# A fused adaLN block with top-2 experts on one Trainium2 core: products stored by goal rows, weights on ScalarE, the half sum on ScalarE

## The chip, the cores and the metric

The kernel runs on one core of a Trainium2 chip. The metric is the device time of one execution in microseconds (us); lower is better. The core's engines work side by side: TensorE (PE in the profile; PEld is its weight load), VectorE (DVE), ScalarE (ACT), GpSimd (POOL) and SyncE (SP, which here only issues DMAs). Each works through its own queue in order, and waits where its program names a semaphore.

## The reference

The input is 8 batches of 256 tokens with 256 columns. Per batch six modulation vectors come from a conditioning row. In outline:

```
h = layernorm(x) * (1 + ca) + sa
x = x + ga * attention(h)              # 16 heads of 128
h = layernorm(x) * (1 + cb) + sb
p = softmax(h @ gate_w.T)              # 8 experts
w, e = top_k(p, 2); w = w / w.sum()
out = sum over the two e: w * ((silu(h @ w_gate[e]) * (h @ w_up[e])) @ w_down[e])
out += sigmoid(h @ shgate_w) * ((silu(h @ sg) * (h @ su)) @ sd)     # shared expert
x = x + gb * out
```

One thing is particular to the attention: its value product sums the probabilities over the queries (`bhqk,bhkd->bhkd`). So a head needs only the column sums of the normalised probabilities, which then scale V.

## The kernel before

All matmuls are float32r with each operand split into a high and a low part; the helper `three` (L502) makes three matmuls of 256 columns for each product.

**Attention.** The work is 128 units of one batch and one head. A step of the software pipeline runs one stage of eight units at once, by the table `LAG`: scores one step after the projections, exponentials after two, the sum of the probabilities (`qsum_p`) after three, the product with V, its split and the output projection after four to seven. In a step ScalarE copies `qsum` (L828), splits the values (`o_hi`, L833), makes two exponentials (L813), scales and copies `qk_hi` (L808) and splits `psum` (`psum_hi`, L823). VectorE makes `qk_lo` (L1113), the row maxima, `rinv` (L1123), the values (L1140) and `psum` (L1133). POOL makes `o_lo` and `psum_lo`, the low parts of the projection's and the sum's operands. A head's scores are two tiles of 128 queries; `psum` is the first tile times its `rinv` (the "half sum", L1511 on POOL, for the units of batch 0 L1127 on VectorE) plus the second times its own. So each unit passes `rinv` (VectorE), half sum (POOL), `psum` (VectorE), `psum_hi` (ScalarE), `psum_lo` (POOL). At step 0 of each batch POOL also does `modulate2` (L1529), two operations of 512 columns for the batch two before.

**Routing.** The tokens are routed in three groups: batches 0 to 3, 4 and 5, and 6 and 7 (`GROUPS`, in tiles of 128 tokens). VectorE finds the two experts, their weights and the place of each token in the expert's rows. POOL's `scatter` (L1564) writes each tile of tokens by an indirect DMA into `xs`, once for each choice: 32 scatters. `SCATTER_STEPS` places those of the first two groups among the attention steps of batches 5, 6 and 7, and the last eight stand behind POOL's attention work.

**MoE.** There are 55 items: 16 tiles of the shared expert and 39 blocks of 128 routed rows (17 that the first two groups fill, then 22). Each iteration transposes the next item's tokens, makes the features of one item and finishes the two before it. The order is 2 shared tiles, 17 blocks, 3 shared tiles, 22 blocks, 11 shared tiles. In the trace TensorE spends 2.17 us on a routed item and 3.54 us on a shared one. SP loads a block's rows from `xs` into a ring of eight (`load_rows`, L463) and stores its product from a ring of eight into `ys` (`store_rows`, L478), all in one queue. The rest of the routing of the last batches lies in the first iterations, by tables (`LN7_AT`, `CHOICE_AT`, `RANK_AT`, `PLACE_AT`, `LIST_AT`, from L354); its last part, `rows_back` (L1357), works out in which row of `ys` each token's two products lie.

**The end.** When all 39 stores have landed, POOL fetches the products of each tile by two indirect DMAs (`gather`, L1575, 32 of them). VectorE's `add_products` (L1450) weighs and adds them: four linked operations of 256 columns for each of 16 tiles, the first from iteration 50 on (`SUM_AT`). SP stores each tile.

Of the kernel before, what the change touches and what calls it, by code (L numbers as in the profile page):

```python
# [5 lines left out]
P = 128  # L6
# [19 lines left out]
def adaln_block(nc, x, w_qkv, w_o, w_gu, w_down, sh_gu, sh_down, gate_t, cond, wmod, ident_in, upper_in,  # L26
                consts_in, modd, xs, ys, out):
    B, S, D = x.shape
    HD = w_o.shape[0]
# [24 lines left out]
    LEAD, MID = 2, 3  # L54
# [8 lines left out]
    with ctx:  # L63
# [16 lines left out]
        hrow = at("hrow", [P, NT, D], 17280)  # L80
# [3 lines left out]
        WQH, WQL, WOH, WOL = 33664, 82816, 131968, 148352  # L84
# [30 lines left out]
        EA = 164736  # L115
# [14 lines left out]
        weight = at("weight", [P, 2, NT], KEPT + 1024)  # L130
# [26 lines left out]
        vectors = at("vectors", [P, 13, E], EA + 47616)  # L157
# [15 lines left out]
        chosen_of = at("chosen_of", [P, 2, NT, E], LAST)  # L173
        out_row = at("out_row", [P, 2, NT], LAST + 1024, I32)
        under = at("under", [P, 2, NT], LAST + 1152)
        shift1 = at("shift1", [P, 2, NT], LAST + 1280)
        shift2 = at("shift2", [P, 2, NT], LAST + 1408)
        bound = at("bound", [P, 2, NT], LAST + 1536)
        found = at("found", [P, 2, 32], LAST + 1664)
# [3 lines left out]
        xg = at("xg", [P, RING, D], EA)  # L183
        xT_hi = at("xT_hi", [P, 2, DC, P], EA + 8192, F32R)
        xT_lo = at("xT_lo", [P, 2, DC, P], EA + 10240, F32R)
        silu = at("silu", [P, 2, HS], EA + 12288)
# [99 lines left out]
        out_rows_ready = sem("out_rows_ready")  # L286
# [28 lines left out]
        def f32(ap):  # L315
# [6 lines left out]
        xs_v = xs.rearrange("(e p n) (k d) -> e p (n k) d", e=E, p=P, k=2)  # L322
# [31 lines left out]
        LN7_AT = {(1, 0): (0,), (1, 1): (1, 2), (1, 2): (3, 4), (2, 0): (5, 6), (2, 1): (7, 8), (2, 2): (9, 10),  # L354
                  (3, 0): (11, 12), (3, 1): (13,), (3, 2): (14,), (4, 0): (15,), (4, 1): (16,)}
        TOKENS7_AT, LOGITS7_AT = 5, 6
        CHOICE_AT = {(7, 2): 0, (8, 1): 1, (9, 0): 2, (10, 0): 3, (11, 0): 4, (12, 0): 5, (16, 2): 6}
        EXP_AT = 7
        RANK_AT = 13
        PLACE_AT = {(14, 1): 0, (15, 0): 1}  # L360
        LIST_AT = {(15, 2): 0, (16, 0): 1, (17, 0): 2, (18, 0): 3, (19, 0): 4, (20, 0): 5}
        OUT_ROWS_AT = {(21, 0): 0, (22, 0): 1, (23, 0): 2, (24, 0): 3, (25, 0): 4}
        SUM_AT = {of_block[BLOCKS - 1] + 7 + t: t for t in range(NT)}
# [16 lines left out]
        def _(sp):  # L380
# [47 lines left out]
            clear_rows(1)  # L428
            with sp.Fori(2, B - 3) as b:
# [12 lines left out]
            modulation_rows(B - 2)  # L442

# [19 lines left out]
            def load_rows(j):  # L463
# [9 lines left out]
                if j >= RING:  # L473
                    sp.wait_ge(xT_made, of_block[j - RING] + 1)
                r = nc.sync.value_load(block_row[0:1, j:j + 1], min_val=0, max_val=E * CAP - P)
                sp.dma_start(xg[:, j % RING, :], xs[bass.ds(r, P), :]).then_inc(xg_in[j % RING], 16)

            def store_rows(j):  # L478
                sp.wait_ge(down_out, of_block[j] + 1)
                sp.dma_start(ys[j * P:(j + 1) * P, :], y_ring[:, j % Y_RING, :]).then_inc(ys_out[j % Y_RING], 16)  # L480

            for j in range(RING):
                load_rows(j)
            for j in range(BLOCKS):
                if j == FIRST - 3:
# [1175 lines left out]
```

## Time and profile before

| | us |
|---|---|
| median of 3 runs (756.05 to 757.84) | 756.05 |
| the profiled execution's own time | 757.59 |
| its span in the trace | 755.8 |
| TensorE busy (share of the span) | 685.7 (91%) |
| VectorE busy | 566.4 (75%) |
| ScalarE busy | 435.2 (58%) |
| GpSimd busy | 382.3 (51%) |
| mean granted clock of TensorE | 0.969 |

The span is what the trace covers; the own time is what the execution reported. Matmuls overlap their successors, so a matmul row of 0.28 us follows the one before at 0.12 us when TensorE doesn't wait. In rows of the trace `bank` is PSUM, `[a <-X b L n]` is idle time of the engine before that instruction and what ended it, and `xN` a run of like instructions.

### The profile page before, as it was taken

How to read it: one execution, taken by the hardware profiler on the slowest of the kernel's cores; microseconds unless marked ns; L12 is line 12 of the kernel's file. 1: busy time of each engine (PE TensorE's matmuls, PEld its weight loads, DVE VectorE, ACT ScalarE, POOL GpSimd, SP SyncE). 2: the span in 40 equal slices, each digit the busy share in tenths (PEclk: the TensorE clock that was granted, in tenths of full speed). 3: DMA queues.
4: the chain of work that ended last, by engine and by line, in shares of the span. 5: the costliest groups of instructions: out<-in, count | busy, mean ns of one | idle time of the engine just before them, and what ended most of it. 6: DMA issues, size and time to landing. Idle time of an engine off the chain costs nothing.

```text
span 755.8 us, 17180 instructions
## 1 busy us (share of the span) xinstructions
PE 685.7 (91%) x5374; PEld 671.7 (89%) x5374; DVE 566.4 (75%) x1443; ACT 435.2 (58%) x1329; POOL 382.3 (51%) x474
## 2 busy tenths in 40 slices
PE   4988999999999999999999999998747998999980
PEld 4988999999999999999998999997747988999980
DVE  4899878868868877886886689688945566654488
ACT  3777666666666666666554666665544653555430
POOL 3567555555565565556377765646772004000673
PEclk9999999999999999999999999999976999999995
DMA  7647500070051016000011000014223223332243
GB/s 240 181 113 238 164 1 4 13 237 1 15 176 60 14 46 190 0 15 16 1 43 37 34 30 1 16 60 124 59 90 117 74 92 112 97 121 72 85 136 122
DMA packets 74879, 61.39 MB, mean 81 GB/s; under 512 B 4576, under 2 KB 69232, under 8 KB 74808
## 3 DMA queue, kind: packets, MB, share of 16 engines
q1 hardware_dynamic: 71736, 52.11, 22.6%
q0 software_dynamic: 3072, 8.39, 3.4%
q8 instruction: 37, 0.61, 0.3%
q14 instruction: 34, 0.28, 0.1%
HBM read 32.28 MB, written 28.21 MB: 80 GB/s over the span
## 4 chain that ended last, share of the span: by engine, by line
PE 68%; DVE 15%; POOL 7%; issue 6%; ACT 2%; DMA 1%; SPq 0%; POOLq 0%; DVEq 0%; ACTq 0%
PE bank L502 46%; PE bank L684 5%; PE bank L686 4%; PE bank L685 4%; POOL xs L1570 3%; DVE psum L1137 2%; DVE smax L1121 2%; PE bank L741 2%; DVE qk_lo L1115 2%; POOL probs L1514 1%; PE bank L631 1%; PE bank L632 1%; PE bank L703 1%; DVE probs L1130 1%; POOL o_lo L1526 1%
## 5 line engine op out<-in xcount | busy, mean ns | idle before, releaser
L502 PE MATMUL bank<-h_hi,wq_hi 128*128 128x256 f32 (+1 forms) x768 | 221.7, 289 | 4.3 <-DVE h_lo L987 4.3
L502 PE MATMUL bank<-h_hi,wq_lo 128*128 128x256 f32 (+1 forms) x768 | 219.1, 285 | 0.0
L502 PE MATMUL bank<-h_lo,wq_hi 128*128 128x256 f32 (+1 forms) x768 | 218.9, 285 | 0.0
L1520 POOL TENSOR_TENSOR psum_lo<-psum,psum_hi 128x256 fp32r<-128x256 f32 x128 | 96.3, 752 | 134.2 <-ACT psum_hi L800 134.2
L502 PEld LDWEIGHTS bank<-h_hi,wq_hi 128*128 128x128 f32 x768 | 149.2, 194 | 4.8 <-POOL wq_lo L1507 4.7
L502 PEld LDWEIGHTS bank<-h_hi,wq_lo 128*128 128x128 f32 x768 | 149.3, 194 | 0.0
L502 PEld LDWEIGHTS bank<-h_lo,wq_hi 128*128 128x128 f32 x768 | 149.2, 194 | 0.0
L1137 DVE SCALAR_TENSOR_TENSOR psum<-probs,rinv 128x256 f32<-128x256 f32 x128 | 95.8, 748 | 40.2 <-POOL probs L1514 38.5
L818 ACT ACTIVATE probs<-bank,smax 128x256 f32<-128x256 f32 x256 | 118.1, 470 | 0.0
L800 ACT ACTIVATE psum_hi<-psum 128x256 fp32r<-128x256 f32 x128 | 53.8, 421 | 97.6 <-DVE psum L1137 95.4
L1526 POOL TENSOR_TENSOR o_lo<-vals,o_hi 128x256 fp32r<-128x256 f32 x128 | 96.1, 750 | 23.2 <-ACT o_hi L800 23.0
L800 ACT ACTIVATE qsum<-bank 128x256 f32<-128x256 f32 x128 | 48.6, 379 | 95.2 <-PE bank L632 95.0
L1121 DVE TENSOR_REDUCE smax<-bank 128x2 f32<-128x512 f32 x128 | 87.6, 684 | 17.1 <-PE bank L502 16.0
L1514 POOL TENSOR_TENSOR probs<-probs,rinv 128x256 f32<-128x256 f32 x115 | 71.0, 617 | 53.5 <-DVE rinv L1125 52.2
L502 PE MATMUL bank<-qk_hi 128*128 128x256 f32 x256 | 75.2, 294 | 19.5 <-DVE qk_lo L1115 19.4
L1144 DVE TENSOR_TENSOR vals<-bank,qsum 128x256 f32<-128x256 f32 x128 | 53.6, 419 | 51.3 <-ACT qsum L800 50.6
L1115 DVE SCALAR_TENSOR_TENSOR qk_lo<-bank,qk_hi 128x512 fp32r<-128x512 f32 x128 | 86.8, 678 | 2.9 <-ACT qk_hi L811 2.8
L502 PE MATMUL bank<-o_hi,wo_hi 128*128 128x256 f32 x256 | 75.3, 294 | 8.4 <-POOL o_lo L1526 6.6
L811 ACT ACTIVATE qk_hi<-bank 128x512 fp32r<-128x512 f32 x128 | 77.0, 602 | 9.3 <-PE bank L502 9.2
L502 PE MATMUL bank<-o_lo,wo_hi 128*128 128x256 f32 x256 | 74.3, 290 | 0.0
L502 PE MATMUL bank<-o_hi,wo_lo 128*128 128x256 f32 x256 | 74.2, 290 | 0.0
L1580 POOL DMA_INDIRECT y<-ys,out_row x32 | 33.4, 1044 | 78.1 <-DMA ys<-y_ring 68.7
(205 smaller groups left out, 1762.9 us busy)
## 6 DMA issues: line engine op xcount, KB each, us to landing
xs<-zeros SPq DMA_DIRECT2D x8, 2048.0 KB, 12.7
wraw<-in_w_qkv SPq DMA_DIRECT2D x48, 128.0 KB, 2.5
xg<-xs SPq DMA_DIRECT2D x39, 128.0 KB, 2.0
ys<-y_ring SPq DMA_DIRECT2D x39, 128.0 KB, 1.7
eg_raw<-in_w_gu SPq DMA_DIRECT2D x8, 352.0 KB, 3.1
x_ln<-in_x SPq DMA_DIRECT2D x8, 256.0 KB, 2.8
wraw<-in_w_o SPq DMA_DIRECT2D x16, 128.0 KB, 2.5
x<-in_x SPq DMA_DIRECT2D x8, 256.0 KB, 4.0
```

Of the source, the lines that this page charges most:

```text
L502: mm = nc.tensor.matmul(dst, lhs[k][i], rhs[k][j], start=start and k == 0 and m == 0, stop=stop and k == n - 1 and m == 2, skip_group_chec ...
L684: nc.tensor.matmul(dst, l_hi, r_hi, start=k == 0, stop=False)
L800: return nc.scalar.activation(dst, src, ACT.Copy)
L811: nc.scalar.activation(qk_hi[:, g % 2], qk_ps[g % 2], ACT.Copy, scale=ROOT).then_inc(qk_hi_done, 1)
L818: e = nc.scalar.activation(probs[:, r, t, :], s_ps[r][:, t, :], ACT.Exp, bias=smax[:, r, t:t + 1], scale=1.0, accum_out=rsum[:, r, t:t + 1])
L1115: nc.vector.scalar_tensor_tensor(qk_lo[:, g % 2], qk_ps[g % 2], ROOT, f32(qk_hi[:, g % 2]), ALU.mult, ALU.subtract).then_inc(qk_lo_done, 1)
L1121: nc.vector.tensor_reduce(smax[:, r, :], s_ps[r], AX_X, ALU.max, negate=True).then_inc(smax_done, 1)
L1137: nc.vector.scalar_tensor_tensor(psum[:, r, :], probs[:, r, 1, :], rinv[:, r, 1:2], probs[:, r, 0, :], ALU.mult, ALU.add).then_inc(psum_do ...
L1144: nc.vector.tensor_tensor(vals[:, r, :], v_ps[r][:, 0, :], qsum[:, r, :], ALU.mult).then_inc(vals_done, 1)
L1514: nc.gpsimd.tensor_tensor(probs[:, r, 0, :], probs[:, r, 0, :], rinv[:, r, 0:1].to_broadcast([P, S]), ALU.mult).then_inc(half_done, 1)
L1520: nc.gpsimd.tensor_tensor(psum_lo[:, r, :], psum[:, r, :], f32(psum_hi[:, r, :]), ALU.subtract).then_inc(psum_lo_done, 1)
L1526: nc.gpsimd.tensor_tensor(o_lo[:, r, :], vals[:, r, :], f32(o_hi[:, r, :]), ALU.subtract).then_inc(o_lo_done, 1)
```

## The change

- **Rows.** A row of `xs` and of a token's copy `hrow` gets two more columns: the weight of the choice, and its goal, the row of `ys` that the product belongs to. The goals of the first choices come from a small input (`ids_in`); for second choices POOL copies the second weights and adds 2048 to the goals between the two kinds of scatters. A group's first choices are all scattered ahead of its second ones.
- **Products.** ScalarE scales a block's product by the weight column as it leaves PSUM (L981). VectorE puts a spare goal into empty rows (L1444). POOL's `send_products` stores a block by an indirect DMA to the goal rows. SP only loads; a load waits until the block eight before it has been stored.
- **The end.** When all is stored, SP loads first and second products with 16 plain loads of 256 KB, POOL adds the two (8 operations of 512 columns), and VectorE has two operations a batch for them. The shared part has two operations a batch of its own, spread over the MoE iterations (`SHARED_ADD_AT`). There are 8 stores of 256 KB. `rows_back` is gone.
- **Order.** 4 shared tiles, 17 blocks, 5 shared tiles, 22 blocks, 7 shared tiles; the routing in the first iterations is two iterations earlier. POOL has 7 sends ahead of the last group's first scatters, 3 more ahead of its second ones, and 29 behind.
- **Half sum.** The half sums that were POOL's are ScalarE's now, between `qsum` and `o_hi`.

The core of the diff:

```diff
-    LEAD, MID = 2, 3
+    LEAD, MID = 4, 5
...
-        SUM_AT = {of_block[BLOCKS - 1] + 7 + t: t for t in range(NT)}
+        SECOND_AT, LAST_BLOCK = of_block[FIRST], of_block[BLOCKS - 1]
+        SHARED_ADD_AT = {max(of_tile[TT * b + 1] + 3, SECOND_AT + 2 + 2 * b): b for b in range(B)}
+        SUM_AT = {LAST_BLOCK + 5: (0,), LAST_BLOCK + 6: (1,), LAST_BLOCK + 7: (2, 3), LAST_BLOCK + 8: (4,)}
+
+        SENT_BEFORE = (7, 10)
...
                 if j >= RING:
-                    sp.wait_ge(xT_made, of_block[j - RING] + 1)
+                    sp.wait_ge(ys_out[j % RING], 16 * (j // RING))
...
+            for r in range(Y_RING):
+                sp.wait_ge(ys_out[r], 16 * len(range(r, BLOCKS, Y_RING)))
+            for b in range(B):
+                for k, y in enumerate((y1, y2)):
+                    sp.dma_start(y[:, TT * b:TT * (b + 1), :], ys_v[k, b]).then_inc(y_in[b], 16)
...
+            def half_sum(b, g, u):
+                r = g % 2
+                act.wait_ge(rinv_done, u + 1)
+                nc.scalar.activation(probs[:, r, 0, :], probs[:, r, 0, :], ACT.Copy,
+                                     scale=rinv[:, r, 0:1]).then_inc(half_done, 1)
...
-                    copy(y_ring[:, n % Y_RING, :], y_ps).then_inc(down_out, 1)
+                    nc.scalar.activation(y_ring[:, n % Y_RING, :], y_ps, ACT.Copy,
+                                         scale=xg[:, n % RING, WEIGHT]).then_inc(down_out, 1)
...
+                    goal = xg[:, n % RING, GOAL].bitcast(I32)
+                    tt(goal, goal, spare[:, n:n + 1], ALU.max).then_inc(goal_done, 1)
...
+            def add_shared(b):
...
+                link(sum_chain, tt(hrow[:, q, TOKEN], hrow[:, q, TOKEN], wide_gate(b), ALU.mult))
+                link(sum_chain, tt(x1[:, q, :], x1[:, q, :], hrow[:, q, TOKEN], ALU.add))
+
+            def add_products(b):
+                q = slice(TT * b, TT * (b + 1))
+                dve.wait_ge(y_sum, b + 1)
+                link(sum_chain, tt(y1[:, q, :], y1[:, q, :], wide_gate(b), ALU.mult))
+                tt(x1[:, q, :], x1[:, q, :], y1[:, q, :], ALU.add).then_inc(x2_done, 1)
...
+                if t == first and k == 1:
+
+                    for r in range(first, first + size):
+                        pool.wait_ge(row_dma[r], 16)
+                    nc.gpsimd.tensor_copy(hrow[:, q, D], weight[:, q])
+                    goal = hrow[:, q, D + 1].bitcast(I32)
+                    nc.gpsimd.tensor_scalar(goal, goal, B * S, None, ALU.add).then_inc(next_choice, 1)
+                    pool.wait_ge(next_choice, w + 1)
...
+            def send_products(j):
+                pool.wait_ge(goal_done, j + 1)
+                pool.wait_ge(down_out, of_block[j] + 1)
                 nc.gpsimd.indirect_dma_start(
...
+                    out=ys, out_offset=bass.IndirectOffsetOnAxis(ap=xg[:, j % RING, GOAL].bitcast(I32), axis=0),
+                    in_=y_ring[:, j % Y_RING, :], in_offset=None, bounds_check=BLOCKS * P + 2 * B * S - 1,
+                    oob_is_err=False).then_inc(ys_out[j % Y_RING], 16)
```

The change moves instructions at three places. The first is ScalarE's step in the attention loop (probs is the tile of probabilities that the half sum scales). Before:

```order
L800 ACTIVATE qsum<-bank 128x256 [waits v_made,vals_done]
L800 ACTIVATE o_hi<-vals 128x256 [waits vals_done,wo_done]
L818 ACTIVATE probs,rsum<-bank,smax 128x256 [waits smax_done,psum_done]
L818 ACTIVATE probs,rsum<-bank,smax 128x256
L811 ACTIVATE qk_hi<-bank 128x512 [waits s_made,qk_made]
L800 ACTIVATE psum_hi<-psum 128x256 [waits psum_done,v_made]
```

Now:

```order
L819 ACTIVATE qsum<-bank 128x256 [waits v_made,vals_done]
L845 ACTIVATE probs<-probs,rinv 128x256 [waits rinv_done]
L819 ACTIVATE o_hi<-vals 128x256 [waits vals_done,wo_done]
L837 ACTIVATE probs,rsum<-bank,smax 128x256 [waits smax_done,psum_done]
L837 ACTIVATE probs,rsum<-bank,smax 128x256
L830 ACTIVATE qk_hi<-bank 128x512 [waits s_made,qk_made]
L819 ACTIVATE psum_hi<-psum 128x256 [waits psum_done,v_made]
```

One operation with a wait of its own has come in ahead of the split of the values. The second place is POOL in steps 0 and 1 of batch 6, where group 0's second choices begin in the changed kernel (yT is the tile that `modulate2` works on, hrow the tokens with weight and goal). Before:

```order
L1520 TENSOR_TENSOR psum_lo<-psum,psum_hi 128x256 [waits psum_hi_done]
L1535 TENSOR_TENSOR yT<-yT,rowbuf 128x512 [waits rows_in,xn2_done]
L1537 TENSOR_TENSOR yT<-yT,rowbuf 128x512 [waits h2_mul]
L1570 DMA xs<-hrow,row_i 16384x256
L1514 TENSOR_TENSOR probs<-probs,rinv 128x256 [waits rinv_done]
L1526 TENSOR_TENSOR o_lo<-vals,o_hi 128x256 [waits o_hi_done]
L1520 TENSOR_TENSOR psum_lo<-psum,psum_hi 128x256 [waits psum_hi_done]
L1570 DMA xs<-hrow,row_i 16384x256
```

Now:

```order
L1532 TENSOR_TENSOR psum_lo<-psum,psum_hi 128x256 [waits psum_hi_done]
L1547 TENSOR_TENSOR yT<-yT,rowbuf 128x512 [waits rows_in,xn2_done]
L1549 TENSOR_TENSOR yT<-yT,rowbuf 128x512 [waits h2_mul]
L1598 DMA xs<-hrow,row_i 16512x258
L1538 TENSOR_TENSOR o_lo<-vals,o_hi 128x256 [waits o_hi_done]
L1532 TENSOR_TENSOR psum_lo<-psum,psum_hi 128x256 [waits psum_hi_done]
L1594 COPY hrow<-weight 128x8 [waits row_dma4,row_dma5,row_dma3,row_dma6,row_dma2,row_dma7,row_dma1,row_dma0]
L1596 ISA
L1596 TENSOR_SCALAR hrow<-hrow 128x8
L1598 DMA xs<-hrow,row_i 16512x258 [waits next_choice]
```

The half sum has left, and a copy that waits for eight scatters, an ISA row and an addition stand ahead of the next scatter. [...] The third place is the end of VectorE's queue (y_135 holds the sums that POOL made, x_51 the residual). Before, its last rows are one such group of four after another, one for each tile:

```order
L1457 SCALAR_TENSOR_TENSOR y_139<-y_139,weight,hrow 128x256 [waits down_out,row_dma7]
L1458 SCALAR_TENSOR_TENSOR y_139<-y_140,weight,y_139 128x256 [waits sum_chain]
L1459 TENSOR_TENSOR y_139<-y_139,gb_rows 128x256 [waits sum_chain]
L1460 TENSOR_TENSOR x_51<-x_51,y_139 128x256 [waits sum_chain]
```

Now (L1469 and L1470 are the shared part, L1475 and L1476 the products):

```order
L1452 TENSOR_TENSOR feat<-silu,bank 128x352 [waits fT_made,silu_done]
L1015 TENSOR_TENSOR fT_lo<-bank,fT_hi 128x384 [waits down_made,fT_hi_done]
L1475 TENSOR_TENSOR y_135<-y_135,gb_rows 128x512 [waits y_sum]
L1476 TENSOR_TENSOR x_51<-x_51,y_135 128x512 [waits sum_chain]
L1475 TENSOR_TENSOR y_135<-y_135,gb_rows 128x512 [waits y_sum]
L1476 TENSOR_TENSOR x_51<-x_51,y_135 128x512 [waits sum_chain]
L1015 TENSOR_TENSOR fT_lo<-bank,fT_hi 128x384 [waits down_made,fT_hi_done]
L1469 TENSOR_TENSOR hrow<-hrow,gb_rows 128x2x256 [waits down_out]
L1470 TENSOR_TENSOR x_51<-x_51,hrow 128x512 [waits sum_chain]
L1475 TENSOR_TENSOR y_135<-y_135,gb_rows 128x512 [waits y_sum,sum_chain]
L1476 TENSOR_TENSOR x_51<-x_51,y_135 128x512 [waits sum_chain]
```

Behind it stand the shared pair of the last batch and three more pairs for products. The weights have left VectorE's part of the end, two tiles go into one operation, and the shared part has operations of its own.

## Rows read from the trace of the kernel before

**Rows 1.** windows of the trace: window, its length, busy time of each engine, PEclk (granted clock), DMA share, GB/s.

```profile
100.00:300.00 200.00, 200.00 (x1674) 200.00 (x1673) 158.49 (x391) 127.95 (x415) 111.75 (x158) 1.00 0.24 72
640.00:720.00 80.00, 80.00 (x577) 77.95 (x576) 41.49 (x109) 41.36 (x122) 13.51 (x14) 0.98 0.30 94
734.80:755.80 21.00, 0.21 (x2) 0.01 (x1) 17.80 (x42) 0.47 (x1) 8.46 (x8) 0.60 0.40 126
```

**Rows 2.** timelines of the stall in batch 6: POOL, then DVE, then PE.

```profile
411.94 1.29 POOL L1537 TENSOR_TENSOR yT<-yT,rowbuf 128x512 f32<-128x512 f32 x1
413.38 1.01 POOL L1570 DMA_INDIRECT xs<-hrow,row_i  x1 [0.15 <-issue]
...
415.16 0.86 DVE L1137 SCALAR_TENSOR_TENSOR psum<-probs,rinv 128x256 f32<-128x256 f32 x1 [4.29 <-POOL probs L1514]
...
417.27 0.39 PE L502 MATMUL bank<-qk_hi 128*128 128x256 f32 x1 [1.91 <-DVE qk_lo L1115]
...
424.35 0.28 PE L502 MATMUL bank<-o_hi,wo_hi 128*128 128x256 f32 x1
```

**Rows 3.** windows at that stall and behind it.

```profile
415.00:419.00 4.00, 2.09 (x16) 1.89 (x15) 2.55 (x5) 2.79 (x8) 2.94 (x5) 0.91 0.21 67
419.00:423.00 4.00, 4.00 (x25) 4.00 (x25) 2.27 (x5) 1.84 (x8) 2.95 (x5) 0.66 0.09 33
```

**Rows 4.** waits of DVE in 480 to 580: total, times, longest.

```profile
DVE psum L1137 <- POOL probs L1514: 14.2, 10, 5.8
```

**Rows 5.** waits of PE in 636 to 640.

```profile
PE bank L703 <- DMA xg<-xs: 2.3, 1, 2.3
```

**Rows 6.** windows in the MoE stage, around the start of the second blocks.

```profile
636.00:640.00 4.00, 1.36 (x9) 1.00 (x8) 1.23 (x5) 0.77 (x2) 0.00 (x0) 1.00 0.30 93
640.00:644.00 4.00, 4.00 (x20) 3.92 (x19) 1.62 (x6) 0.95 (x2) 0.00 (x0) 0.57 0.36 106
```

**Rows 7.** timeline of DVE at the end.

```profile
730.23 0.52 DVE L1441 TENSOR_TENSOR feat<-silu,bank 128x352 f32<-128x352 f32 x1 [0.50 <-ACT silu L932]
730.67 0.55 DVE L987 TENSOR_TENSOR fT_lo<-bank,fT_hi 128x384 fp32r<-128x384 f32 x1
...
753.26 0.42 DVE L1460 TENSOR_TENSOR x<-x,y 128x256 f32<-128x256 f32 x1
```

**Rows 8.** timeline of one steady attention step: start, length, instruction, idle before it.

```profile
217.42 0.67 DVE L1115 SCALAR_TENSOR_TENSOR qk_lo<-bank,qk_hi 128x512 fp32r<-128x512 f32 x1
...
218.82 0.28 PE L502 MATMUL bank<-qk_hi 128*128 128x256 f32 x1
```

**Rows 9.** DMA issues, the whole kernel: KB each, median us to landing.

```profile
x_ln<-in_x SPq DMA_DIRECT2D x8, 256.0 KB, 2.8
...
out<-x SPq DMA_DIRECT2D x16, 128.0 KB, 1.7
...
xs<-hrow,row_i POOLq DMA_INDIRECT x32, 2.5
```

**Rows 10.** window of the fastest stretch of DMA near the start.

```profile
64.00:66.00 2.00, 2.00 (x19) 2.00 (x18) 1.89 (x2) 1.12 (x5) 1.81 (x2) 1.00 1.02 304
```

**Rows 11.** page, part 5: cost of a half sum, and of a ScalarE copy of equal size.

```profile
L800 ACT ACTIVATE psum_hi<-psum 128x256 fp32r<-128x256 f32 x128 | 53.8, 421 | 97.6 <-DVE psum L1137 95.4
...
L1514 POOL TENSOR_TENSOR probs<-probs,rinv 128x256 f32<-128x256 f32 x115 | 71.0, 617 | 53.5 <-DVE rinv L1125 52.2
```

**Rows 12.** timelines of two steps of the last batch: POOL, then DVE.

```profile
552.75 0.63 POOL L1514 TENSOR_TENSOR probs<-probs,rinv 128x256 f32<-128x256 f32 x1
...
554.93 1.40 POOL L1520 TENSOR_TENSOR psum_lo<-psum,psum_hi 128x256 fp32r<-128x256 f32 x1 [0.88 <-ACT psum_hi L800]
...
553.49 0.85 DVE L1137 SCALAR_TENSOR_TENSOR psum<-probs,rinv 128x256 f32<-128x256 f32 x1 [2.52 <-POOL probs L1514]
...
562.10 0.85 DVE L1137 SCALAR_TENSOR_TENSOR psum<-probs,rinv 128x256 f32<-128x256 f32 x1 [5.76 <-POOL probs L1514]
```

**Rows 13.** timeline, POOL's first instruction.

```profile
8.97 3.58 POOL L1507 TENSOR_TENSOR wq_lo<-wraw,wq_hi 128x768 fp32r<-128x768 f32 x2 [8.51 <-ACT wo_hi L800]
```

More of the change, by code:

```diff
@@ L172, in adaln_block @@
         LAST = EA + 18432
[L173 to L179, printed above, removed]
+        found = at("found", [P, 2, 32], LAST)
+        spare = at("spare", [P, BLOCKS], LAST + 256, I32)
         RING, Y_RING = 8, 8
[L183 to L186, printed above, removed]
+        xg = at("xg", [P, RING, DW], EA)
+        xT_hi = at("xT_hi", [P, 2, DC, P], EA + 8256, F32R)
+        xT_lo = at("xT_lo", [P, 2, DC, P], EA + 10304, F32R)
+        silu = at("silu", [P, 2, HS], EA + 12352)
         feat = at("feat", [P, 2, HS], EA + 20480)
@@ L285, in adaln_block @@
         list_ready = sem("list_ready")
-        out_rows_ready = sem("out_rows_ready")
+        ids_loaded = sem("ids_loaded")
+        spare_in_done = sem("spare_in_done")
+        goal_done = sem("goal_done")
+        ids_done = sem("ids_done")
+        next_choice = sem("next_choice")
+        y_in = [sem(f"y_in{b}") for b in range(B)]
+        y_sum = sem("y_sum")
         row_dma = [sem(f"row_dma{t}") for t in range(NT)]
@@ L860, in step @@
                 turn(b, h, LAG["qsum"], query_sums)
+                if some(b, 1):
+                    turn(b, h, LAG["qsum_p"], half_sum)
                 turn(b, h, LAG["split"], split_values)
@@ L1486, in iteration @@
                 between(i, 2)
-                if i in SUM_AT:
-                    add_products(SUM_AT[i])
+                if i in SHARED_ADD_AT:
+                    add_shared(SHARED_ADD_AT[i])
+                for b in SUM_AT.get(i, ()):
+                    add_products(b)
             for k in range(LAG["wo"]):
@@ L1496, in _ @@
             gated_output(B - 1)
-            for i in range(LAST_YT, max(NI + 2, max(SUM_AT) + 1)):
+            for i in range(LAST_YT, max(NI + 2, max(SHARED_ADD_AT) + 1)):
                 if i == LAST_YT:
@@ L1500, in _ @@
                 iteration(i)
+            for b in range(sum(len(v) for v in SUM_AT.values()), B):
+                add_products(b)
         @block.gpsimd
@@ L1596, in _ @@
                     sent += n
-            for n in range(sent, 2 * NT):
+            first, size = GROUPS[2]
+            for j in range(SENT_BEFORE[0]):
+                send_products(j)
+            for n in range(2 * first, 2 * first + size):
                 scatter(n)
-            for t in range(NT):
-                for k in range(2):
-                    gather(t, k)
+            for j in range(*SENT_BEFORE):
+                send_products(j)
+            for n in range(2 * first + size, 2 * NT):
+                scatter(n)
+            for j in range(SENT_BEFORE[1], BLOCKS):
+                send_products(j)
+            for b in range(B):
+                q = slice(TT * b, TT * (b + 1))
+                pool.wait_ge(y_in[b], 32)
+                nc.gpsimd.tensor_tensor(y1[:, q, :], y1[:, q, :], y2[:, q, :], ALU.add).then_inc(y_sum, 1)
 _INS = ["L0_attn_x", "L0_attn_w_qkv", "L0_attn_w_o", "L0_ffn_gate_w", "L0_ffn_w_gate", "L0_ffn_w_up",
@@ L1625 @@
     padded[:down.shape[0]] = down
+    blocks = (2 * a["L0_attn_x"].shape[0] * a["L0_attn_x"].shape[1] + E * (P - 1)) // P
     gate = np.zeros((dim, E + 2), np.float32)
```

192 lines of the change are left out of this document (87 added, 105 removed).

## The prediction, made before the changed kernel ran

> **What bounds the kernel now.** I read the windows first, to see which engine sets the pace in which stage. From 100 to 300 us TensorE is busy all 200 us at full clock, and again all 80 us from 640 to 720 us; in both, VectorE, ScalarE and GpSimd (POOL) have room [rows 1]. An instruction added to them there costs nothing as long as it stays inside that room, and one removed gives nothing. Time can come only from the stretches where TensorE idles. There are four: the start (the first 80 us, which the change leaves alone but for small loads), one stall in batch 6, the last attention batch, and the MoE stage's wait for its second blocks. Then comes the end: in the last 21 us TensorE has 0.21 us left to do and VectorE is busy 17.8 us [rows 1].
>
> Next I read the waits and the timelines of those stretches. In batch 6, POOL does two 128x512 operations and a scatter ahead of a half sum; VectorE's full sum stands behind that half sum and idles 4.29 us, its qk_lo comes late, and TensorE idles 1.91 us [rows 2]. [...] In the last batch the same wait adds up to 14.2 us in ten places [rows 4]. Before the second blocks TensorE waits for the load of a block's rows [rows 5], is busy 1.36 of 4 us, and then runs at 0.57 [rows 6].
>
> **Part by part.** *The end.* Before, VectorE makes 12 tiles' sums after the first feature transposition shown: from 731.14 (its next operation) to 753.68, less one more such operation (0.47), that is 1.84 us a tile [rows 7]. After, a batch of two tiles costs two operations of 512 columns for the products; those for the shared part lie in the MoE stage but for the last two batches. A 128x512 operation of VectorE takes 0.67, take 0.68 [rows 8]. From the end of the same feature product (730.75) there remain two fT_lo (0.94), the sums of batches 2 and 3 (2.7), shared part 6 (1.4), sum 4 (1.4), shared part 7 (1.4) and sums 5 to 7 (4.1): 11.9 us, so the chain ends at 742.65 instead of 753.68, −11.0. Against that, one iteration just before has 4.3 us of VectorE work in TensorE's 3.54 (+0.8), and the last store is 256 KB instead of 128: a 256 KB load lands in 2.8, a 128 KB store in 1.7 [rows 9], so 0 to +1.1, taken +0.7. Sum **−9.5**.
>
> The other path to the end must stay shorter. The last block is now item 47 of 55, not 43, so its product is ready some 21 us before TensorE's end. (It leaves its iteration with five items of 3.54 and the last one's drain of 3.3 to go.) Then come one send (1.0 + 2.5, priced as a scatter) [rows 2, 9], 4.2 MB of plain loads at 304 GB/s (13.8) [rows 10], their landing (2.8), and POOL's last sum (1.3, as its 128x512 operation) [rows 2]: about 21.5, some 7 us before VectorE's chain ends. Batch 0's sum is ready 8.3 us after the last product by the same prices (two loads of 256 KB, one a little behind the other: 3.5), and VectorE asks for it three iterations, 10.6 us, after. Both hidden; if this cover is gone, VectorE waits in the middle of the last iterations and TensorE behind it.
>
> *The second blocks.* Four more shared tiles (3.54 us each, 14 us) now lie ahead of them, and the routing of the last batch is two iterations earlier. On POOL's queue the last group's scatters now stand behind ten sends that wait for ScalarE's products: block 9 leaves in iteration 15, 38 us into the stage (4 shared items, 11 routed of 2.17); then a landing, four scatters and another landing (2.5 + 5.2 + 2.5) and a load (2) make 51. The second blocks begin after 9 shared items and 17 routed, at 69. On SP's queue the loads of later blocks no longer stand behind stores, but each waits for its ring place's send to land. What goes is the idle 2.64 us and 43% of 4 us at the lower clock (1.7) [rows 6]: **−4.3**. It can't be more. There a block's way (send, landing, load) takes about 6 us of the four iterations (8.7 us) that the ring gives; hidden.
>
> *The half sum.* ScalarE gets the 115 operations of 128x256, about 0.42 each [rows 11]. They lie between qsum and o_hi, so the exponentials and qk_hi come 0.3 to 0.4 later in the step, while the reciprocals they wait for come early. In the steady step VectorE starts qk_lo 1.4 us before TensorE's scores [rows 8], and ScalarE is busy 128 of 200 us [rows 1]; with 52 half sums of 0.42 it is 150. Cost zero there. POOL loses 71 us of work, which the steady stage doesn't show either. The gain lies where POOL is late. Batch 6: 1.91 idle + 0.2 + 1.36 of clock [rows 2, 3], **−3.5**.
>
> *The last batch.* In the two steps shown, POOL's queue runs without a gap save for two waits of 0.88 on psum_hi, which waits for VectorE's sum, which waits for POOL's half sum [rows 12]. Off POOL, two half sums (about 0.64 each) and both waits go: −3.0, of 8.3 us of waits (2.52 + 5.76). At the same ratio the other 5.9 of the 14.2 [rows 4] give −2.1. Two new small operations of POOL there cost at most 0.3 each. Sum **−4.5**. Bounds: 0, if TensorE finds another operand late, since POOL's o_lo and VectorE's qk_lo hold it too; −14.2, if every such wait was TensorE's.
>
> *POOL's new operations in batch 6.* [...] The last first choice is issued by 413.2, lands 2.5 later [rows 2, 9]; then copy 0.3, ISA, add 0.3, scatter 1.3, o_lo 0.75: 418.4 + 4.3 = 422.7. TensorE wants that o_lo at 424.35 [rows 2] less the 3.5 just gained, 420.85. It idles 1.8, and then pays 1.6 of clock as it did before [rows 3]: **+3.4**. [...]
>
> [...]
>
> *Together* −9.5 −4.3 −3.5 −4.5 +3.4 = −18.4. The profiled execution's own time is 757.59 for a span of 755.8, 1.54 above the median of 756.05; 757.59 − 18.4 = 739.2, on the median **737.6 us**. Goal columns (39 of 0.15 us), the scaled eviction and the wider rows lie under TensorE's bound in the MoE stage, where VectorE and ScalarE are busy half the time [rows 1].
>
> **Rivals.** *The ISA row is free*: then +3.4 falls away, 734.2; with twice the gain in the last batch as well, 729.7. [...] *The last batch opens fully* (−14.2): 727.9; against it, o_lo and qk_lo waits stay. [...] *The end collides*: POOL's eight sums (10 us) run beside VectorE's. VectorE's 128x256 full sum took 0.85 beside a POOL operation [rows 12], an add of that size without one 0.42 [rows 7]; at that price a 512-column operation loses 0.8 and eight lose 6.4: 744. Loads at half the rate (13.8 more) would end 6.4 us behind VectorE's chain instead of ahead of it, 744 too. [...]
>
> *Slower: ScalarE's chain becomes attention's bound.* If the half sum waits for the reciprocal in each step, qk_hi is late by more than the 1.4 us of slack and each of 115 units grows by 0.3 to 0.4: 737.6 + 115 x 0.35 = 778. It decides once the wait at the half sum exceeds about 1 us a step. Against it: the reciprocal stands right behind qk_lo on VectorE, ahead of ScalarE's qsum. That the indirect stores of single rows don't keep up with a block each 2.17 us would also show as a wait in the ring; POOL's 1.3 a store speaks against it.
>
> **Chances.** Forecast as summed, 733 to 743: 0.47. ISA free, 729 to 735: 0.17. Last batch fully open, 726 to 732: 0.08. Dear edits or a collision, 743 to 748: 0.20. Hardly any change (rivals together): 0.03. Slower by ScalarE or the ring: 0.05. About 0.3%, 2.3 us, is what a measurement of this kernel can tell from no change. The range **728 to 747** leaves out the far ends and the slow case. Faster 0.92, same 0.03, slower 0.05.
>
> **What would show it.** Right: TensorE busy all the time in a steady window; no PE idle before the second blocks; VectorE's sums ending about 8 us after TensorE's last matmul; a gap on POOL at the add of about 4 us, with a TensorE stall and a lower clock behind it. Wrong: a wait of ScalarE on rinv in each step, PE waits for xg inside the second blocks, VectorE waiting for POOL's sums, or the last batch's idle time unchanged.

## The result, and the profile after

| | before | changed |
|---|---|---|
| median of 4 runs | 756.41 (756.05 to 757.84) | 744.82 (743.54 to 745.56) |
| profiled execution's own time, span | 757.59, 755.8 | 744.42, 742.6 |

The ratio is 0.9831 [0.9814, 0.9847]: faster by 11.6 us on the medians, which is under 2% but clear of the spread of the runs. The prediction was 737.6 us within 728 to 747. The sign and the range held; the gain was 18.4 in the forecast and 11.6 on the chip. The time lies in the part of the range that was given to a collision or dear edits (743 to 748, with a chance of 0.20), not in the 733 to 743 of the sum. And the gain doesn't lie where the sum had it: the MoE stage and the end, forecast at −13.8 together, gave −0.4, and attention, forecast at −4.6, gave −11.3.

To see where, I cut each trace at five of TensorE's matmuls: the first output projection of units 0, 76, 112 and 127, and the very last matmul. The stage from unit 0 to unit 76 agrees within 0.07 us in all profiles of this study (307.27 to 307.34), so this stage can be compared to a tenth; so can unit 76 to 112, which took 146.47 to 146.50 in the twelve kernels that have the half sum on ScalarE. The last batch can't: with the same attention it took 67.0 to 68.9 in these twelve. The start before unit 0 can't: it took between 42.4 and 45.6 us with the same instructions, so the 1.5 us that separate the two profiles there are chance.

| stage (us) | before | changed | difference | predicted |
|---|---|---|---|---|
| start to unit 0 | 44.19 | 42.68 | −1.5 | 0 |
| unit 0 to 76 | 307.33 | 307.32 | 0 | 0 |
| unit 76 to 112 (end of batch 4 to start of batch 7) | 152.64 | 146.49 | −6.2 | −3.5 + 3.4 |
| unit 112 to 127 (last batch) | 72.26 | 67.18 | −5.1 | −4.5 |
| unit 127 to the last matmul (MoE) | 158.31 | 169.97 | +11.7 | −3.5 |
| last matmul to the span's end | 21.07 | 8.96 | −12.1 | −10.3 |

(The last two predicted values are −4.3 + 0.8, and −11.0 + 0.7.) The MoE stage took 11.7 us instead of giving 3.5. Windows of the changed kernel, columns as in [rows 1]:

```profile
100.00:300.00 200.00, 200.00 (x1674) 200.00 (x1674) 148.25 (x393) 145.88 (x461) 85.96 (x107) 1.00 0.25 72
410.00:424.00 14.00, 14.00 (x119) 14.00 (x119) 7.71 (x17) 10.62 (x35) 10.65 (x15) 1.00 0.20 61
640.00:720.00 80.00, 77.85 (x563) 74.48 (x562) 46.44 (x125) 42.55 (x120) 26.07 (x25) 1.00 0.30 96
728.00:734.00 6.00, 4.99 (x21) 4.50 (x21) 5.83 (x10) 0.97 (x2) 0.43 (x1) 0.50 0.38 134
```

The steady stage is as bound by TensorE as in [rows 1], with ScalarE at 146 us for 128; the stall of [rows 2, 3] is gone; but TensorE idles 2.2 us from 640 to 720, a stretch that was full, and its last matmuls run at a granted clock of 0.50. From the page's costliest groups:

```profile
L845 ACT ACTIVATE probs<-probs,rinv 128x256 f32<-128x256 f32 x115 | 58.2, 506 | 34.9 <-DVE rinv L1153 34.4
...
L1165 DVE SCALAR_TENSOR_TENSOR psum<-probs,rinv 128x256 f32<-128x256 f32 x128 | 68.9, 539 | 8.1 <-ACT probs L845 6.4
```

A half sum costs ScalarE 0.51 us (0.42 in the forecast), against 0.62 on POOL [rows 11], and ScalarE waits 34 us in all for the reciprocals, which the steady stage absorbs. VectorE's full sum waits 8.1 us in place of 40.2, and takes 0.54 instead of 0.75 (both from the page of before). That it runs less beside POOL now would explain the second; this was not tested.

**POOL's new operations.** Timeline of POOL in step 1 of batch 6:

```profile
412.92 0.20 POOL L1594 COPY hrow<-weight 128x8 f32<-128x8 f32 x1 [1.75 <-DMA xs<-hrow,row_i]
413.20 0.26 POOL L1596 TENSOR_SCALAR hrow<-hrow 128x8 int32<-128x8 int32 x1
414.26 1.08 POOL L1598 DMA_INDIRECT xs<-hrow,row_i  x1 [0.80 <-POOL hrow L1596]
```

The copy ends at 413.12 and the addition starts at 413.20: the ISA row between them has no room for more than 0.08 us.

**The MoE stage.** Timelines of POOL, then TensorE, around 610 to 622 us:

```profile
609.23 0.97 POOL L1606 DMA_INDIRECT ys<-y_ring,xg  x1 [1.79 <-DVE xg L1444]
611.06 0.97 POOL L1598 DMA_INDIRECT xs<-hrow,row_i  x1 [0.85 <-issue]
...
614.90 0.98 POOL L1598 DMA_INDIRECT xs<-hrow,row_i  x1 [0.30 <-issue]
616.18 1.14 POOL L1606 DMA_INDIRECT ys<-y_ring,xg  x1 [0.30 <-issue]
...
622.14 0.69 PE L722 MATMUL bank<-ident,xg 128*128 128x128 f32 x2 [2.58 <-DMA xg<-xs]
```

Seven sends, then four scatters in a row: the eighth send (block 7) goes out at 616.18, some 5.5 us after its product (ScalarE's row ends at 610.6). Block 15 may be loaded only when that send has landed, and TensorE waits 2.58 us for it. The wait of [rows 5] has not gone; it has moved from block 17 to block 15, and with it the lower clock behind it (0.71 granted from 620 to 625). Then, among the second blocks, VectorE's and TensorE's timelines:

```profile
659.96 0.68 DVE L1469 TENSOR_TENSOR hrow<-hrow,gb_rows 128x512 f32<-128x512 f32 x1
660.68 0.69 DVE L1470 TENSOR_TENSOR x<-x,hrow 128x512 f32<-128x512 f32 x1
661.40 0.42 DVE L1015 TENSOR_TENSOR xT_lo<-bank,xT_hi 128x256 fp32r<-128x256 f32 x1
...
657.73 0.43 PE L703 MATMUL bank<-eg_hi,xT_hi 128*128 x1 [0.54 <-issue]
...
662.86 0.42 PE L703 MATMUL bank<-eg_hi,xT_hi 128*128 x1 [0.47 <-issue]
```

A pair of shared additions stands between VectorE's two operations of an item, and two routed items take 5.13 us (657.73 to 662.86) instead of 4.34; there are four such places. Last, VectorE, POOL and TensorE near the end:

```profile
713.29 0.68 DVE L1469 TENSOR_TENSOR hrow<-hrow,gb_rows 128x512 f32<-128x512 f32 x1
714.01 1.66 DVE L1470 TENSOR_TENSOR x<-x,hrow 128x512 f32<-128x512 f32 x1
...
722.31 1.66 DVE L1470 TENSOR_TENSOR x<-x,hrow 128x512 f32<-128x512 f32 x1
724.00 1.64 DVE L1475 TENSOR_TENSOR y<-y,gb_rows 128x512 f32<-128x512 f32 x1
...
739.43 0.69 DVE L1476 TENSOR_TENSOR x<-x,y 128x512 f32<-128x512 f32 x1
...
713.53 1.59 POOL L1637 TENSOR_TENSOR y<-y,y 128x512 f32<-128x512 f32 x1 [5.06 <-DMA y<-ys]
716.94 6.48 POOL L1637 TENSOR_TENSOR y<-y,y 128x512 f32<-128x512 f32 x4 [1.82 <-DMA y<-ys]
...
728.35 0.87 PE L760 MATMUL bank<-ident,feat 128*128 128x128 f32 x3 [4.68 <-DVE fT_lo L1015]
```

While POOL makes its sums (713.5 to 728.4), six of VectorE's 512-column operations take 1.63 to 1.80 us instead of 0.69. VectorE falls behind by 5.9 us, TensorE waits 4.68 for it, and then works at a granted clock of 0.50 to its end. VectorE itself has only one gap, of 0.32 us, between 713.3 and its last row, so by this the end of the kernel comes up to 5.9 us later.

### The profile page after: what moved, and what is told of

Its sections match the earlier page's. It is cut to its first block, busy times and chain, and to the rows that moved or that the text cites. A ratio compares the mean times of both kernels' runs of the same rounds, so it can differ in the third digit from the quotient of the medians.

```text
span 742.6 us, 17221 instructions
## 1 busy us (share of the span) xinstructions
PE 685.3 (92%) x5374; PEld 671.3 (90%) x5374; DVE 543.9 (73%) x1438; ACT 483.4 (65%) x1444; POOL 340.7 (46%) x381
## 4 chain that ended last, share of the span: by engine, by line
PE 74%; DVE 13%; issue 5%; ACT 3%; POOL 2%; DMA 1%; SPq 0%; ACTq 0%; POOLq 0%; DVEq 0%
PE bank L521 51%; PE bank L703 5%; PE bank L705 4%; PE bank L704 4%; PE bank L651 2%; PE bank L650 2%; PE bank L760 2%; DVE probs L1158 2%; PE bank L722 2%; DVE qk_lo L1143 1%; DVE smax L1149 1%; DVE psum L1165 1%; POOL xs L1598 1%; PE bank L596 1%; PE bank L537 1%
## 5 line engine op out<-in xcount | busy, mean ns | idle before, releaser
L1538 POOL TENSOR_TENSOR o_lo<-vals,o_hi 128x256 fp32r<-128x256 f32 x128 | 102.6, 802 | 144.8 <-ACT o_hi L819 144.3
L819 ACT ACTIVATE qsum<-bank 128x256 f32<-128x256 f32 x128 | 48.9, 382 | 77.2 <-PE bank L651 76.7
L1606 POOL DMA_INDIRECT ys<-y_ring,xg x39 | 38.2, 979 | 94.7 <-ACT y_ring L980 66.2
L845 ACT ACTIVATE probs<-probs,rinv 128x256 f32<-128x256 f32 x115 | 58.2, 506 | 34.9 <-DVE rinv L1153 34.4
L1165 DVE SCALAR_TENSOR_TENSOR psum<-probs,rinv 128x256 f32<-128x256 f32 x128 | 68.9, 539 | 8.1 <-ACT probs L845 6.4
L521 PE MATMUL bank<-qk_lo,qk_hi 128*128 128x256 f32 x256 | 72.6, 284 | 0.0
```

The costliest lines, as they stand in the source:

```text
L521: mm = nc.tensor.matmul(dst, lhs[k][i], rhs[k][j], start=start and k == 0 and m == 0, stop=stop and k == n - 1 and m == 2, skip_group_chec ...
L819: return nc.scalar.activation(dst, src, ACT.Copy)
L845: nc.scalar.activation(probs[:, r, 0, :], probs[:, r, 0, :], ACT.Copy, scale=rinv[:, r, 0:1]).then_inc(half_done, 1)
L1165: nc.vector.scalar_tensor_tensor(psum[:, r, :], probs[:, r, 1, :], rinv[:, r, 1:2], probs[:, r, 0, :], ALU.mult, ALU.add).then_inc(psum_do ...
L1538: nc.gpsimd.tensor_tensor(o_lo[:, r, :], vals[:, r, :], f32(o_hi[:, r, :]), ALU.subtract).then_inc(o_lo_done, 1)
L1606: nc.gpsimd.indirect_dma_start(out=ys, out_offset=bass.IndirectOffsetOnAxis(ap=xg[:, j % RING, GOAL].bitcast(I32), axis=0), in_=y_ring[:, ...
```

## The experiments

Three questions: did the half sum win the attention, what are the three losses of the MoE stage, and what did the order of the items do? Ratios are to the kernel before. Stage times are those of the table above.

**The half sum back on POOL.**

```diff
-                if some(b, 1):
-                    turn(b, h, LAG["qsum_p"], half_sum)      # ScalarE
...
+                if some(b, 1):
+                    turn(b, h, LAG["qsum_p"], half_sum)      # POOL
```

> The changed kernel with the half sums back on POOL, all else as changed. Theory (the 11.3 us won in attention, 6.3 in batches 5 and 6 and 5.0 in the last batch, come from the half sum leaving POOL's queue): VectorE's full sum waits for POOL again behind modulate2 and the scatters, TensorE stalls in batch 6 again, and the time is 9 to 12 us above the changed kernel, 754 to 757 us. Rival (they come from the new order of the scatters and the shorter POOL queue around them): at most 3 us above, 745 to 748, with no long wait of the full sum.

756.03 us, ratio 0.9989 [0.9967, 1.0011]. Unit 76 to 112 takes 154.20 and unit 112 to 127 72.92, so the move is worth 7.7 and 5.7 us there. The stall is back as it was, on VectorE's timeline:

```profile
416.53 0.86 DVE L1163 SCALAR_TENSOR_TENSOR psum<-probs,rinv 128x256 f32<-128x256 f32 x1 [4.29 <-POOL probs L1552]
```

The theory holds. (The 5.7 carries the spread of the last batch, some 2 us.) The first of the two stages is also 1.6 us longer than before the change: the new waits in POOL's queue would cost that much while the half sum stands behind them, which was not tested by itself. Once it doesn't, TensorE has no wait left in that stage but one of 1.3 us for yT, as before. All other parts of the change together gave nothing that can be told from noise.

**One scatter behind a send, instead of four in a row.**

```diff
-        SENT_BEFORE = (7, 10)
+        SCATTER_BEHIND = (6, 7, 8, 9, 11, 12, 13, 14)
```

> The changed kernel with one scatter of the last group behind each of the sends 6 to 9 and 11 to 14, in place of four in a row twice. Theory (TensorE's wait of 2.6 us for block rows at 622 us is a ring load that waited for a send queued behind four scatters; the clock fell for 4 us behind it): both go, -4.4 us, 740.4 us, and the second blocks still find their rows. Rival 1 (the load itself or its landing is slow): the wait stays, 744 to 745. Rival 2 (the last scatters now come so late that the second blocks wait): a wait of 2 us or more moves to the first second block, 744 to 747.

739.64 us, ratio 0.9771 [0.9739, 0.9804]. TensorE's waits from 600 to 700 us are then

```profile
PE bank L703 <- issue: 2.1, 4, 0.6
PE bank L703 <- DVE feat L1452: 0.2, 1, 0.2
```

No wait for rows is left; the four gaps are the next experiment's. From the first transposition of block 0 to that of block 17 TensorE takes 60.8 us for 65.1, so the part that the theory speaks of gave 4.3 for 4.4. The medians differ by 5.2; the rest is within the spread of the runs. The theory holds.

**The shared additions moved into shared iterations.**

```diff
-        SHARED_ADD_AT = {max(of_tile[TT * b + 1] + 3, SECOND_AT + 2 + 2 * b): b for b in range(B)}
+        SHARED_ADD_AT = {22: 0, 23: 1, 25: 2, 49: 3, 51: 4, 53: 5, 55: 6, 57: 7}
```

> The changed kernel with the four pairs of shared additions that stand in iterations 28, 30, 32 and 34 (routed items) put into iterations 22, 23, 25 and 49 (shared items). Theory (such a pair of 1.4 us doesn't fit into a routed iteration: two of these take 5.13 us with it and 4.33 without): TensorE's four gaps of about 0.5 us behind block transpositions go, -3.2 us, 741.6 us. Rival (the gaps come from the loads of rows or the sends): the gaps stay where they are, 744 to 745.

743.81 us, ratio 0.9808 [0.9775, 0.9841]. The gaps went (0.2 us of such waits are left for 2.3), but the time fell by 1 us, the MoE stage by 1.5. What they are worth shows where they stood: from the first transposition of block 17 to that of block 38 TensorE takes 48.9 us for 51.6, which is 2.7 less, at full clock in both. Elsewhere other things took part of it back: the wait for block 15's rows grew from 2.58 to 3.24, the clock behind it stayed low for longer (0.50 from 625 to 630, for 0.95), and a wait of 1.1 for fT_lo came in at the end. So the cause of the gaps is shown, and their worth in that stretch.

**POOL's sums given to VectorE, and to DMAs.** In the first, VectorE adds the two products itself; in the second, DMAs that add bring the second products:

```diff
-                nc.gpsimd.tensor_tensor(y1[:, q, :], y1[:, q, :], y2[:, q, :], ALU.add).then_inc(y_sum, 1)
+                link(sum_chain, tt(y1[:, q, :], y1[:, q, :], y2[:, q, :], ALU.add))            # first
+                pool.dma_start(y1[:, q, :], ys_v[1, b], accum_op=ALU.add)                      # second
```

> The changed kernel with POOL's eight sums done by VectorE, one operation more a batch. Theory (VectorE's 512-column operations take 1.65 us instead of 0.69 in the last 30 us because POOL's sums hold them up): the six long ones fall to 0.69 (-5.8), eight more of 0.69 come in (+5.5), TensorE's 4.7 us wait for fT_lo shrinks below 2, and the time is 743 to 746 us. Rival (the loads that write into the buffers at the same time slow VectorE): operations stay at 1.65, eight more of them come in, 751 to 757 us.

> The changed kernel with neither POOL nor VectorE adding the two products: SP loads the first ones, and eight DMAs from POOL's queue load the second ones and add them on the way into the buffer. Theory (POOL's sums hold up VectorE's 512-column operations): all of these take 0.69 us, TensorE's 4.7 us wait for fT_lo falls below 1.5, the drain behind it runs less at half clock, and the time falls by 4 to 7 us against the changed kernel, 738 to 741. Rival 1 (what slows them is the loads landing in the buffers): they stay at 1.65 and the time at 743 to 746. Rival 2 (loads that add are slow): VectorE waits for them at the end, 748 or more.

747.66 us, ratio 0.9875 [0.9833, 0.9916], and 747.54 us, ratio 0.9879 [0.9848, 0.9910]. Rows of VectorE in the first, then in the second:

```profile
716.18 0.68 DVE L1475 TENSOR_TENSOR y<-y,y 128x512 f32<-128x512 f32 x1
716.90 0.69 DVE L1476 TENSOR_TENSOR y<-y,gb_rows 128x512 f32<-128x512 f32 x1
```

```profile
724.91 0.69 DVE L1474 TENSOR_TENSOR y<-y,gb_rows 128x512 f32<-128x512 f32 x1 [5.05 <-DMA y<-ys]
```

In both, every 512-column operation takes 0.68 or 0.69, though the loads land in the same stretch. So POOL's sums were what stretched them, and the rival falls. But both missed their expected times, for TensorE still waits 2.9 us for fT_lo in the first and 3.4 for xT_lo in the second. Neither is faster than the changed kernel: the first exchanges 5.9 us of delay for eight operations more (MoE stage −5.5, end +2.7; the median says +2.8, and four runs don't decide between them), the second has VectorE stand 5.05 us for sums that come late.

**The order of before, 2 shared tiles ahead and 3 in the middle.**

```diff
-    LEAD, MID = 4, 5
+    LEAD, MID = 2, 3
```

> The changed kernel with 2 shared tiles ahead and 3 in the middle again, 11 at the end. Theory of the prediction (four more shared tiles ahead of the second blocks are what removes their wait): TensorE waits some 2 us or more for the rows of the first second block again, with a lower clock behind it, +2 to +4 us there. Rival (the earlier routing alone removes it, and more shared tiles at the end only give POOL's sums more cover): no such wait; the loads and sums lie 14 us further from the end, VectorE's long operations are hidden better, and the time is 0 to 4 us below the changed kernel, 741 to 745.

749.23 us, ratio 0.9895 [0.9866, 0.9923]: neither. The second blocks don't wait; block 15 does, for 6.8 us:

```profile
612.16 0.97 POOL L1598 DMA_INDIRECT xs<-hrow,row_i  x1 [5.90 <-issue]
...
622.83 0.69 PE L722 MATMUL bank<-ident,xg 128*128 128x128 f32 x2 [6.79 <-DMA xg<-xs]
```

POOL stands 5.9 us ahead of the first scatter, where the program waits for the rows that VectorE makes in iteration 13, and two shared items fewer lie ahead of that; its sends stand behind. (The profile names no releaser here; that it is this wait is read from the program.) With more tiles ahead the rows are there in time: here the order serves the queue of sends, not the second blocks directly. Nor did more shared tiles at the end hide VectorE's long operations: TensorE waits 4.4 us in all for xT_lo, most of it near 719. Both numbers were changed at once, so this run doesn't say which of the two matters.

**Together.** First the three mends at once: scatters between sends, additions moved, DMAs that add.

> The changed kernel with the scatters between the sends, the four shared additions in iterations 22, 23, 25 and 49, and the sums made by DMAs. If the three losses are independent: -5 (scatters between sends, as measured), -3 (the four gaps, with no ring wait to take it back) and -5 (no sums on POOL): about 732 us, 729 to 735. If the end is bound by VectorE's remaining work whatever goes before it, the first two still move the whole end: not above 737.

738.98 us, ratio 0.9757 [0.9732, 0.9782]: above both expectations. VectorE waits 5.74 us at iteration 52 for the first sums and TensorE 4.12 behind it. So the same with the sums asked for from iteration 54 on:

> As three_mended, with VectorE's product sums asked for two iterations later (54: batches 0 and 1, 55: 2, 56: 3 and 4). Theory (in three_mended the DMAs that add deliver the first pair of batches 15 us after the last send, and VectorE, which stands waiting for it at iteration 52, keeps TensorE from its next item for 4.1 us): that wait goes, TensorE ends 4 to 7 us earlier, but VectorE's own work behind it is the same, so the time falls only by 1 to 3 us, 736 to 738. Rival (TensorE's late end is what sets the time): 732 to 734.

735.5 us, ratio 0.9711 [0.9679, 0.9744]; the last matmul comes 6 us earlier and the end after it is 1.9 longer, as the theory has it, a little more than its range.

> 2 shared tiles ahead, 5 in the middle, 9 at the end; one scatter behind each of the sends 9 to 16 (in time for the rows of the last group, which are ready at iteration 13); shared additions in shared iterations; DMAs that add; sums in iterations 52 to 56. Theory (two more shared items behind the last block give VectorE 4 us more room to make its sums under TensorE's work): no ring wait, VectorE ends about 4 us after TensorE's last matmul instead of 7 to 9, 731 to 736 us. Rival (the last scatters, behind send 16, make the first second block late): a wait of 2 to 4 us for rows near 640 us, 735 to 739.

> As two_ahead_mended with POOL's eight sums in place of the DMAs that add. Theory (POOL's sums make VectorE's operations beside them 1 us longer; here they run at iterations 50 to 53, while VectorE has one or two such operations an iteration): up to six long operations, partly in VectorE's room, 0 to 5 us above two_ahead_mended. [...]

743.51 us, ratio 0.9819 [0.9789, 0.9848], and 745.27 us, ratio 0.9849 [0.9815, 0.9882]. In both the last scatters came too late, as the rival of the first has it: TensorE waits 5.0 us for the rows of the first second block, in the first as

```profile
639.73 0.69 PE L721 MATMUL bank<-ident,xg 128*128 128x128 f32 x2 [4.96 <-DMA xg<-xs]
```

With one scatter behind each of eight sends POOL needs about 2.56 us a block (two operations at 1.28), and TensorE 2.17; with the scatters begun three sends later than above, the last one was late. (This is read from the rates.) With POOL's sums it is 1.8 us more than with the DMAs, inside the theory's 0 to 5 and not clear of the spread of the runs.

> As mended_later_sums, with 4 shared tiles ahead, 3 in the middle and 9 at the end, and with VectorE adding the products of batches 0 and 1 itself (three operations of 0.69 each, in iterations 50 and 52, where it stands idle in mended_later_sums), the other six batches by DMAs that add. Theory (what is left at the end is VectorE's work behind TensorE's last matmul, 8.9 us in mended_later_sums): four operations more lie under TensorE's work and the shared tiles give two more iterations of room: 2 to 4 us less than mended_later_sums, 731.5 to 733.5 us. Rival (the second blocks come 7 us earlier and their rows are then late): TensorE waits for rows near 640 us, 734 to 738.

740.0 us, ratio 0.9764 [0.9737, 0.9790]: again the rival, 4.62 us for rows at 641. With three tiles in the middle the second blocks come before their rows, and that outweighs the two more at the end. With five in the middle again:

> As mended_later_sums (4 shared tiles ahead, 5 in the middle, 7 at the end), with VectorE adding the products of batches 0 and 1 itself in iterations 52 and 54, and the sums of 2 and 3 in iteration 56. Theory (in nine_last_mixed_sums the mixed sums did their work and the second blocks' wait of 4.6 us took more than they gave): no wait for rows; VectorE has four operations (2.8 us) less to do behind TensorE's last matmul, 732 to 734.5 us. Rival (the plain loads for batch 0 are not there by iteration 52): VectorE waits there and TensorE behind it, 735 to 738.

733.75 us, ratio 0.9703 [0.9687, 0.9719]: the theory holds. This is the fastest version of the study, 11 us below the changed kernel, and TensorE waits for no rows. VectorE's work behind the last matmul is what is left there, at full speed:

```profile
718.27 0.69 DVE L1480 TENSOR_TENSOR x<-x,y 128x512 f32<-128x512 f32 x1
...
729.60 0.69 DVE L1480 TENSOR_TENSOR x<-x,y 128x512 f32<-128x512 f32 x1
```

## Why the prediction was right, and where it wasn't

The range held partly by luck. Attention came out 6.7 us better than its terms, the MoE stage and the end 13.4 worse, and the time fell into the range because the two errors stand against each other.

**The half sum: right, and undersized.** The forecast of −3.5 counted the stall of [rows 2, 3] alone. Units 76 to 112 gave 6.2, since smaller stalls of the same kind (0.2 to 0.4 us, for qk_lo) stood at scatters of batch 5, and I had read only the deepest stall. Counted from the start of one matmul to that of the next, the stage's 72 matmuls of `qk_hi` alone (two a unit, where TensorE waits for qk_lo) took 12.8 us before and 8.7 after. The lower clock behind the stall (granted 0.66 from 419 to 423 [rows 3], 1.36 us in the forecast, and 1.00 from 410 to 424 in the changed kernel) makes up most of the rest.

**The last batch: right in size, by luck, and wrong in the way.** It gave 5.1 for 4.5. The step "off POOL, two half sums and both waits go: −3.0" took what POOL and VectorE gain for what TensorE gains. VectorE's wait for half sums [rows 4] is gone from this stretch (2.7 us are left, on ScalarE). But TensorE's waits for its two operands stayed (waits from 480 to 580, before, then changed):

```profile
PE bank L502 <- DVE qk_lo L1115: 9.3, 5, 2.3
PE bank L502 <- POOL o_lo L1526: 6.6, 4, 2.6
```

```profile
PE bank L521 <- DVE qk_lo L1143: 9.2, 5, 2.2
PE bank L521 <- POOL o_lo L1538: 7.3, 3, 3.0
```

This is what the prediction itself named as its bound of 0. What did shrink shows in windows of the stage (before, changed, and with the half sum back on POOL):

```profile
504.16:576.42 72.26, 53.68 (x369) 51.07 (x369) 52.34 (x121) 38.95 (x108) 49.17 (x54) 0.85 0.28 86
496.49:563.67 67.18, 50.64 (x368) 48.52 (x368) 52.48 (x121) 45.55 (x126) 42.79 (x44) 0.92 0.30 93
506.44:579.36 72.92, 54.30 (x368) 51.80 (x369) 52.03 (x122) 38.95 (x108) 49.82 (x56) 0.82 0.29 87
```

TensorE idles 2.0 us less (16.5 for 18.6), about as much as its 2.1 us wait for POOL's yT, which is gone. The other 3.0 are busy time for the same matmuls, at a granted clock of 0.92 for 0.85; the forecast had no term for either. The third window says that the gain is the half sum's. Why the granted clock was higher there was not tested.

The slower rival, ScalarE's chain, didn't come: the steady stage is the same to a hundredth of a us.

**POOL's ISA row: wrong.** The forecast's +3.4 holds 4.3 us for this row. No run shows them; they were an estimate of mine, and the dear edits of the chances, a row still dearer than that, didn't come either. The trace leaves the row at most 0.08 us (413.12 to 413.20, above), and with the half sum back on POOL 0.08 again (418.85 to 418.93). The rival that the row is free was right; why it is free was not tested.

**The second blocks: the wait moved.** The step "−4.3, it can't be more" was right for block 17 and wrong for the stage. The ring was checked with the mean pace of sends ("6 us of the four iterations"), not with the four scatters that the same paragraph puts ahead of them in POOL's queue: 4 x 1.28 us of scatters against 2.7 us of slack (8.7 less 6) leave some 2.4, and 2.58 were measured. The scatters spread out won it back.

**The shared additions: cost nothing in the sum, 2.7 us on the chip.** The step "those for the shared part lie in the MoE stage" took VectorE's mean idle share as cover. An item of 2.17 us has no place of 1.4 us in it, though VectorE is idle half of the time. By the rows the price is 4 x 0.8 us; moving the additions gave 2.7 in that stretch.

**The end: its parts sized right, and the rival came with it.** Loads and sums followed their prices: the first sum starts 6.0 us after the last send and the last ends 20.9 after it (21.5 expected), and VectorE's own operations take the 0.68 that was assumed. But "the end collides" held: six operations were 1 us longer, 5.9 of the 6.4 that the rival priced. In the MoE stage it shows as more, 4.7 us of TensorE's wait and some 2.5 at the lower clock (5.0 us busy at a granted 0.50). The stage behind the last matmul is shorter in return, −12.1 for −10.3, since VectorE had worked on while TensorE was late. Such an operation took 0.69 beside loads and 1.66 beside POOL's additions. The rival had rows to price it, 0.85 beside a POOL operation [rows 12] and 0.42 without one [rows 7]; it should have been part of the forecast. Of the 11.7 us of the MoE stage, 4.7 + 2.5 are this collision and 2.7 the four gaps; the ring's wait replaced the one of before at the same price. The last 1.8 agree with the clock behind the last attention matmul: it was 0.70 in the 11.3 us behind unit 127 (TensorE busy 9.1) and 0.90 in the 11.6 us before (busy 8.9), which I estimate at 1.8 us. This is no loss of the change that is shown: in the fastest version the same stretch ran at 1.00.

## What to carry to other kernels

An engine's idle share is cover only in pieces as long as the work put there: look at the longest gap in one turn of the loop, not at the mean. When a new operation joins a queue that feeds a ring, count the longest run of other work ahead of it against the ring's slack. Before GpSimd gets elementwise work beside VectorE's, price both from rows in which they run side by side: here 128x512 operations with two SBUF operands took 1.66 us instead of 0.69 on VectorE, and POOL's additions 1.6 instead of 1.29. And a wait that goes on another engine is a gain only if a wait of the bounding engine goes with it: in the last batch VectorE's waits for half sums fell by 11.5 us, and TensorE's for its operands by nothing.

## What the runs showed of the hardware

- A VectorE operation of 128x512 with two SBUF operands (L1469 to L1476) took 0.68 or 0.69 us beside loads (VectorE making the sums), beside DMAs that add, and beside POOL's indirect DMAs (once 0.75 there, in the run with 2 tiles ahead and all mends).
- Of those that started in the changed kernel while one of POOL's additions ran, six took 1.63 to 1.80 and the last, at 728.13, 0.85. Two that started ahead of or with POOL's addition (713.29 against 713.53, both at 716.94) took 0.68. Three VectorE operations with one operand from PSUM took 0.41, 0.50 and 0.55 beside the same additions (from 719.25 on), against 0.42, 0.52 and 0.55 before these began (from 710.52 on).
- POOL's additions of 128x512 took 1.59 to 1.62 us there. With 2 tiles ahead and POOL's sums, the three from 710.58 on, with none of VectorE's 128x512 operations beside them, took 1.29 each.
- The ISA row ahead of POOL's addition of 2048 had room for at most 0.08 us, in the changed kernel and with the half sum back on POOL.
- A DMA from POOL's queue that adds 256 KB into SBUF landed in 7.7 us (median of eight, in the first run with DMAs that add), against 4.6 for the plain load beside it; with all three mends, the first pair of batches was there 15 us after the last send (702.38, VectorE's first sum at 717.55).
- The start of the kernel, with equal instructions, took 42.4 to 45.6 us, while the next 307 us repeated within 0.07.
